# Cross-attention with a state-space scan: row maxima turned by VectorE, and the projection's normalised tile in two buffers

**Profile.** How to read it: one execution, slowest core, us unless ns; L and a number is a source line. 1 busy time by engine, 2 the same in 40 slices (tenths; PEclk the granted TensorE clock), 3 DMA queues, 4 the chain that set the end, 5 groups by cost and what they waited for, 6 DMA issues and landing times.

```text
span 2337.9 us, 35932 instructions
## 1 busy us (share of the span) xinstructions
PE 2267.2 (97%) x14134; PEld 1311.6 (56%) x14134; DVE 1727.7 (74%) x2167; ACT 1117.8 (48%) x1422; POOL 1584.2 (68%) x1039
## 2 busy tenths in 40 slices
PE   8999989999999999999999999999999999998977
PEld 8998854455555545555555555555555555445754
DVE  5865546788888877878888888887888888746835
ACT  3654423544544444545544544544544454451454
POOL 1200026888888888888888888888888888886301
PEclk9999999999999999999999999999999999999978
DMA  6650225676767777767767777767767777787613
GB/s 242 217 180 10 82 72 118 150 159 156 157 154 155 173 168 173 169 153 162 159 153 178 176 172 163 160 159 157 159 152 156 158 155 159 180 183 196 211 63 144
DMA packets 158678, 365.01 MB, mean 156 GB/s; under 512 B 22511, under 2 KB 62063, under 8 KB 157870
## 3 DMA queue, kind: packets, MB, share of 16 engines
q0 software_dynamic: 59904, 218.13, 45.7%
q1 hardware_dynamic: 98606, 144.58, 19.1%
HBM read 95.41 MB, written 49.02 MB: 62 GB/s over the span
## 4 chain that ended last, share of the span: by engine, by line
PE 90%; DMA 3%; DVE 3%; issue 1%; ACT 1%; POOL 1%; SPq 0%; DVEq 0%; ACTq 0%; POOLq 0%
PE ps L1309 31%; PE ps L1182 11%; PE ps L1284 8%; PE ps L1286 8%; PE ps L1288 8%; PE ps L1146 4%; PE ps L1276 4%; PE ps L1164 3%; PE ps L1154 3%; PE ps L1373 3%; DMA acca<-pt 3%; PE ps L1127 1%; PE ps L1319 1%; DVE mx_part L921 1%; PE ps L1430 1%
## 5 line engine op out<-in xcount | busy, mean ns | idle before, releaser
L716 ACT ACTIVATE pt<-ps 128x1024 f32<-128x1024 f32 x800 | 779.3, 1021 | 910.2 <-PE ps L1288 887.3
L921 DVE TENSOR_REDUCE mx_part<-ps 128x2 f32<-128x1024 f32 x768 | 938.2, 1222 | 350.2 <-PE ps L1182 350.2
L534 POOL TENSOR_TENSOR accp<-accp,pt 128x1024 f32<-128x1024 f32 x416 | 1037.6, 2494 | 233.0 <-ACT pt L716 230.6
L1309 PE MATMUL ps<-pt,v 128*64 128x512 f32 x3328 | 807.0, 606 | 0.0
L994 DVE TENSOR_TENSOR ps<-ps,shb 128x1024 f32<-128x1024 f32 x403 | 493.2, 1224 | 50.8 <-PE ps L1288 50.8
L1309 PEld LDWEIGHTS ps<-pt,v 128*64 128x64 f32 x3328 | 202.1, 136 | 345.0 <-issue 335.1
L1182 PE MATMUL ps<-kk,qh 64*128 64x512 f32 x1536 | 349.2, 451 | 10.0 <-DVE mx_part L921 10.0
L1182 PEld LDWEIGHTS ps<-kk,qh 64*128 64x128 f32 x1536 | 143.3, 183 | 367.8 <-DVE mx_part L921 266.1
L1284 PE MATMUL ps<-qh,kk 64*128 64x512 f32 x1664 | 327.8, 390 | 4.4 <-ACT pt L716 4.4
L1286 PE MATMUL ps<-qh,kk 64*128 64x512 f32 x1664 | 328.2, 390 | 0.0
L1288 PE MATMUL ps<-ql,kk 64*128 64x512 f32 x1664 | 327.7, 389 | 0.0
(11 more groups left out here) (154 smaller groups left out, 1922.3 us busy)
## 6 DMA issues: line engine op xcount, KB each, us to landing
acca<-pt POOLq DMA_DIRECT2D x224, 512.0 KB, 4.9
accb<-pt POOLq DMA_DIRECT2D x160, 512.0 KB, 4.7
q_scratch<-kk SPq DMA_DIRECT2D x32, 512.0 KB, 4.4
acca<-accp POOLq DMA_DIRECT2D x32, 512.0 KB, 4.6
o_scratch<-ost SPq DMA_DIRECT2D x32, 512.0 KB, 3.0
og<-o_scratch SPq DMA_DIRECT2D x32, 512.0 KB, 5.7
shb<-m_scratch SPq DMA_DIRECT2D x31, 512.0 KB, 4.1
xs<-x SPq DMA_DIRECT2D x16, 512.0 KB, 6.4
```

What stands on the lines that cost most here:

```text
L534: nc.gpsimd.tensor_tensor(acc[:, :], acc[:, :], pt[n % PT_SLOTS][:, :], ALU.add).then_inc(added_p, 1)
L716: nc.scalar.activation(pt[n % PT_SLOTS][:, :], src, ACT.Exp, scale=SCALE).then_inc(exped, 1)
L921: nc.vector.tensor_reduce(mx_part[:, m % QT, :, m // QT], src, AX_X, ALU.max).then_inc(max_taken, 1)
L1309: ins = mm(ps[HD * h:HD * (h + 1), 6, :], v[:, t, f:f + HD], pt[n % PT_SLOTS][:, h * QB:(h + 1) * QB], start=(t == 0), stop=(t == NT - 1))
```

**Old kernel.**

| what | before |
| --- | --- |
| time, median of 3 runs (lowest to highest) | 2342.01 us (2337.03 to 2344.16) |
| the profiled execution's own time | 2339.71 us |
| its span | 2337.9 us |
| TensorE busy | 2267.2 us (97%) |
| VectorE busy | 1727.7 us (74%) |
| ScalarE busy | 1117.8 us (48%) |
| GpSimd busy | 1584.2 us (68%) |
| chain of waits, by engine | TensorE 90%, DMA 3%, VectorE 3%, ScalarE 1%, GpSimd 1% |
| one step of a unit, from VectorE's first reduction at 1028.75 to the next at 1032.90 | 4.15 us |
| two rounds of the projection in its middle, from transposes at 2180.33 to transposes at 2195.13 | 14.8 us |
| first projection matmul, and first transposes of the projection stage | 2119.89 us, 2164.32 us |
| one layer norm of the projection, from its statistics at 2231.06 to the next addition at 2236.28 | 5.2 us |
| TensorE busy and granted clock, 2150 to 2200 | 47.69 of 50 us, 1.00 |
| TensorE busy and granted clock, 2260 to 2280 | 12.26 of 20 us, 0.59 |

**Reference program.**

```python
x = _layernorm(builder_state, g1, beta1)
base_n = _layernorm(base_state, g1, beta1)
x = residual + _mha(x, base_n, W_qkv, b_qkv, W_o, b_o)   # softmax(q k^T / 8) v, then W_o
residual = x
xn = _layernorm(x, g2, beta2)
U = (xn @ W_in.T + b_in) @ Bmat
def step(s, u_t):
    s = jax.nn.silu(s @ A.T) + u_t
    return (s, s)
_, states = jax.lax.scan(step, zeros, U.transpose(1, 0, 2))
x = residual + jnp.einsum('bth...', states, Cmat)
mod = program_probs.mean(axis=1) @ W_prog.T + b_prog
return x + mod[:, None, :]
```

**Change tried.** The row maxima of units 1 to 31 no longer pass TensorE and ScalarE. VectorE reduces them at one step and turns blocks of 32 x 32 at the next; four stores put the rows in DRAM, one load brings them to `sh`, another to `shb`. The partial maxima have two buffers. Unit 0 keeps the old way. In the projection TensorE runs three projections ahead and no longer five, each addition on VectorE is followed by its own layer norm, the normalised tile `xn` has two buffers, and ScalarE normalises one tile ahead. A few side steps of the last unit's output and of the mean term move by one or two rounds.

```diff
-AHEAD = 5
-LN_SLOTS = 6
+LN_SLOTS = 4
-def turn_step(u):
-    return NJ - M_LEAD if u else NM * NJ // M_FIRST + 1
+def last_step(u):
+    return NJ - M_LEAD - 1 if u else NM * NJ // M_FIRST
...
 # SyncE
             def spread_shift(w):
                 sp.wait_ge(shift_ready, w + 1)
-                sp.dma_start(m_scratch[w % 2], sh[w % 2][0:HD + 1:HD, :].bitcast(F32)).then_inc(sh_stored, 16)
-                sp.wait_ge(sh_stored, 16 * w)
+                rows = m_scratch[w % 2].rearrange("h (t b i) -> b (h t) i", b=4, i=32)
+                for b in range(4):
+                    sp.dma_start(rows[b], shift_row[32 * b:32 * b + 2 * QT, :]).then_inc(sh_stored, 16)
+                sp.wait_ge(sh_stored, 64 * w)
+                sp.dma_start(sh[w % 2][0:HD + 1:HD, :].bitcast(F32), m_scratch[w % 2]).then_inc(sh_loaded, 16)
                 wait(sp, shifted, tiles_added(w - 1))
                 sp.dma_start(shb[w % 2][:, :, :], ...).then_inc(shb_loaded, 16)
...
 # ScalarE
-                    if j == turn_step(u) and u + 1 < UNITS:
-                        shift(u + 1)
...
             def norm2(d):
                 act.wait_ge(ln2_ready, d + 1)
-                wait(act, n2_turned, 2 * d)
+                wait(act, n2_turned, 2 * (d - 1))
                 for t in range(GT):
-                    ins = nc.scalar.activation(xn[:, t], x1(d)[:, t], ACT.Identity,
+                    ins = nc.scalar.activation(xn[:, d % 2, t], x1(d)[:, t], ACT.Identity,
...
+            norm2(0)
             for d in range(X_G):
-                norm2(d)
+                if d + 1 < X_G:
+                    norm2(d + 1)
...
 # VectorE
             def row_max(w):
                 dve.wait_ge(max_taken, NM * (w + 1))
-                wait(dve, max_turned, w)
-                nc.vector.tensor_reduce(mxp[:, :, 0:HD + 1:HD], mx_part[:, :, :, :], AX_X, ALU.max).then_inc(max_ready, 1)
+                if w == 1:
+                    dve.wait_ge(ones_set, 4)
+                nc.vector.tensor_reduce(mx_row[:, :, :], mx_part[w % 2][:, :, :, :].rearrange("p t h k -> p h t k"), AX_X, ALU.max)\
+                    .then_inc(max_ready, 1)
+            def turn_max(w):
+                dve.wait_ge(max_ready, w + 1)
+                nc.vector.tensor_scalar(shift_col[:, 0:2 * QT], mx_row[:, :, :].rearrange("p h t -> p (h t)"), -1.0, None, ALU.mult)\
+                    .then_inc(shift_col_ready, 1)
+                wait(dve, sh_stored, 64 * (w - 1))
+                dve.wait_ge(shift_col_ready, w)
+                nc.vector.transpose(shift_row[:, :], shift_col[:, :].bitcast(F32)).then_inc(shift_ready, 1)
...
-                        if m == NM - 1:
-                            row_max(w)
+                    if j == last_step(u) + 1 and u + 1 < UNITS:
+                        row_max(u + 1)
+                    if j == last_step(u) + 2 and u + 1 < UNITS:
+                        turn_max(u + 1)
...
-            add_x(0)
             for d in range(X_G):
-                if d == 0:
-                    add_x(1)
-                if d > 1:
-                    add_x(d)
-                norm2_scale(d)
+                project(d)   # the addition of tile d, then its layer norm
...
 # TensorE
-                if t == 0:
-                    pe.wait_ge(shift_ready, u + 1)
+                if t == 0 and u == 0:
+                    pe.wait_ge(shift_ready, 1)
+                if t == 0 and u > 0:
+                    pe.wait_ge(sh_loaded, 16 * u)
...
-                    if ahead and j == turn_step(u):
-                        turn_max(u + 1)
...
-            for d in range(AHEAD):
+            for d in range(OG_SLOTS):   # OG_SLOTS is 3
                 project(d, 0)
                 project(d, 1)
             for d in range(X_G):
-                if d + AHEAD < X_G:
-                    project(d + AHEAD, 0)
+                if d + OG_SLOTS < X_G:
+                    project(d + OG_SLOTS, 0)
                 if d > 0 and d % 2 == 0:
                     finish(d // 2 - 1)
-                if d + AHEAD < X_G:
-                    project(d + AHEAD, 1)
+                if d + OG_SLOTS < X_G:
+                    project(d + OG_SLOTS, 1)
                 turn2(d)
```

More of the change, by code:

```diff
@@ L205, in build @@
         mxp = at("mxp", [P, QT, HD + 1], RR + 11776)
-        mx_part = at("mx_part", [P, QT, 2, 7], RR + 12040)
+        mx_row = at("mx_row", [P, 2, QT], 2576)
+        shift_row = at("shift_row", [P, 32], 2624)
+        shift_col = at("shift_col", [P, 32], 2592, F32R)
+        mx_part = [at("mx_part0", [P, QT, 2, 7], RR + 12040), at("mx_part1", [P, QT, 2, 7], RR + 11808)]
         oraw = at("oraw", [P, QB], RR + 12096)
@@ L228, in build @@
         yb = small[:, 24:26]
-        nmr = at("nmr", [P, LN_SLOTS, GT], RR + 11792)
+        nmr = at("nmr", [P, LN_SLOTS, GT], RR + 11784)
         cu = [small[0:SD, 30:31], small[SD:2 * SD, 30:31]]
@@ L244, in build @@
         nt = at("nt", [P, 2, FC, GW], 34320)
-        xn = at("xn", [P, GT, H], 36368)
-        work = at("work", [P, 1024], 37392)
+        xn = at("xn", [P, 2, GT, H], 36368)
+        work = at("work", [P, 1024], 38416)
         s_all = at("s_all", [P, T], 6656)
@@ L272, in build @@
         bound = work[0:SD, 768:768 + NCH]
-        excess = xn[0:SD, 0, 0:NCH]
+        excess = xn[0:SD, 0, 0, 0:NCH]
         u_tokens = u_low.rearrange("p (k c) -> p c k", c=NCH)
@@ L299, in build @@
         max_turned = sem("max_turned"); shift_ready = sem("shift_ready")
-        scored = sem("scored"); sh_stored = sem("sh_stored"); shb_loaded = sem("shb_loaded")
+        scored = sem("scored"); sh_loaded = sem("sh_loaded"); shift_col_ready = sem("shift_col_ready"); sh_stored = sem("sh_stored"); shb_loaded = sem("shb_loaded")
         shifted = sem("shifted"); exped = sem("exped"); pv_done = sem("pv_done")
@@ L472, in _ @@
                 load_x2(d)
-                if d == 8:
+                if d == 6:
                     fold_den(UNITS - 1)
@@ L481, in _ @@
                         sp.dma_start(at_sb[half * SD:(half + 1) * SD, :], a_t).then_inc(mod_loaded, 16)
-                if d == 11:
+                if d == 9:
                     spread_rden(UNITS - 1)
@@ L524, in _ @@
             ins.then_inc(ones_set, 1)
+            pool.wait_ge(k_stored, 32 * C_G)
+            nc.gpsimd.memset(shift_col[:, :].bitcast(F32), 0.0).then_inc(ones_set, 1)
             def add_tile(u, t):
@@ L601, in _ @@
                 add_bias(d)
-                if d == 11:
+                if d == 10:
                     scale_o(UNITS - 1)
-                if d == 13:
+                if d == 12:
                     low_o(UNITS - 1)
@@ L683, in _, with first_shift @@
                     high_k(g, 3)
[L686 to L691, removed]
+            def first_shift():
+                act.wait_ge(max_turned, 1)
+                act.wait_ge(ones_set, 3)
+                nc.scalar.activation(sh[0][0:HD + 1, :],
+                                     ps[0:HD + 1, 7, :], ACT.Copy, scale=-1.0)                    .then_inc(shift_ready, 1)
             def exp_tile(u, t):
@@ L731, in high_o @@
                 nc.scalar.activation(ost[:, 0], oraw[:, :], ACT.Copy).then_inc(o_hi, 1)
-            shift(0)
+            first_shift()
             for u in range(UNITS):
@@ L788, in _ @@
                     take_den(UNITS - 1)
-                if d == 5:
+                if d == 6:
                     high_o(UNITS - 1)
@@ L915, in take_max @@
             def take_max(w, m, i):
-                if m == 0:
-                    wait(dve, max_ready, w)
+                if m == 0 and w == 1:
+                    dve.wait_ge(max_turned, 1)
+                if m == 0 and w > 1:
+                    dve.wait_ge(max_ready, w - 1)
                 dve.wait_ge(max_done, NM * w + (i + 1))
@@ L920, in take_max, with first_row_max @@
                 if m < NM - 2:
-                    nc.vector.tensor_reduce(mx_part[:, m % QT, :, m // QT], src, AX_X, ALU.max).then_inc(max_taken, 1)
+                    nc.vector.tensor_reduce(mx_part[w % 2][:, m % QT, :, m // QT], src, AX_X, ALU.max).then_inc(max_taken, 1)
                 else:
                     a = 2 * (m - (NM - 2))
-                    nc.vector.tensor_reduce(mx_part[:, a:a + 2, :, 6].rearrange("p q h -> p h q"),
+                    nc.vector.tensor_reduce(mx_part[w % 2][:, a:a + 2, :, 6].rearrange("p q h -> p h q"),
                                             src[:, :, 0:2 * TAIL_N].rearrange("p h (q k) -> p h q k", q=2),
                                             AX_X, ALU.max).then_inc(max_taken, 1)
+            def first_row_max():
+                dve.wait_ge(max_taken, NM)
+                nc.vector.tensor_reduce(mxp[:, :, 0:HD + 1:HD], mx_part[0][:, :, :, :], AX_X, ALU.max).then_inc(max_ready, 1)
             def row_max(w):
                 dve.wait_ge(max_taken, NM * (w + 1))
-                wait(dve, max_turned, w)
```

(31 more changed lines are left out.)

**Forecast.** TensorE was taken to bound the kernel in both changed places (busy 97% of the span, 90% of the chain of waits). Gains of 18 us in the attention and 22 in the projection, 40 off 2342, gave 2302 us, range 2286 to 2322.

**Outcome.** Change in run time: +0.81%.

| | before | after |
| --- | --- | --- |
| median (4 runs of each) | 2342.91 us | 2360.69 us |
| ratio of after to before, 95% interval | | 1.0081 (1.0062 to 1.0101) |
| profiled execution's own time | 2339.71 us | 2362.88 us |
| its span | 2337.9 us | 2361.1 us |
| length of a unit of the attention, median | 55.5 us | 56.8 us |

The change made the kernel slower by 18 us, 0.8%. The unit's length is the distance between two `spread_sum` matmuls, one pair in each unit, in the timeline of TensorE. The two ends of the table's last row are also from that timeline, which splits what the chain of waits merges; so 162.0 us stands where the chain's rows give 163.1.

What follows compares the result with a forecast made beforehand.

Steps and rivals of the forecast that it cites:

- near the end of step 10: Attention loop: VectorE turns the row there, in exchange for TensorE's transposes; no time was given for VectorE's instructions.
- What TensorE saved: Attention loop: without four transposes TensorE does 0.59 us less in each of 31 units, 18 us in all.
- The row's trip: Attention loop: row needed some 8 us later; four stores and a load take 4 to 5 us; no wait, or one.
- trips of 11 us behind the accumulating DMAs: Attention loop, slower case: 3 us of waiting in each of 31 units, 93 us, time 2395 us; chance of slower 0.07.
- The projection: Projection stage: 16 - 4 + 12 = 24 us, less about 2 for VectorE's pace, a gain of 22 us.
- Its end: Last projection to the scan: 36.8 us becomes about 20 us with three rounds left and not five, a gain of 16.
- the start: First five projections: 44 us, of which 27 are TensorE's work; normalising each tile at once gives back about 12 us.
- moved transposes: Projection: some 4 us of transposes moved ahead of the end, taken off the gain.
- VectorE's pace: Projection: VectorE's own pace of 7 us a round takes about 2 us off the gain.

**Why the prediction was wrong.**

The forecast was a gain of 40 us, 18 from the attention and 22 from the projection, and 2302 us, with 2286 to 2322 as its range. The kernel came out at 2360.7 us against 2342.9, 18 us slower.

**The main cause.** The new turn negates the row maxima with a VectorE tensor_scalar of 128 x 8 values, and this instruction waits until GpSimd's running addition ends. It took 2.04 us at the median, each of its 31 instances ended 0.02 to 0.05 us after a GpSimd operation, and with the same values negated by a tensor_reduce it took 0.15 us and the kernel 2303.8 us: a ratio to before of 0.9855 instead of 1.0081, some 53 us. TensorE, which bounds the loop, paid for it twice in a unit. In the step of the turn it waited 1.23 us, as VectorE freed the PSUM banks late. The first step of the next unit took 0.57 us more, as the row's spread copy came late: the row was written 1.9 us later, and its trip through DRAM took 9.9 us where it takes 8.4 with the reduction.

**The step that failed** is the one that had VectorE turn the row "near the end of step 10" and gave its instructions no price. The forecast weighed what TensorE would save and how long the row's two trips by DMA are, and put VectorE's own part at nothing. The runs showed 2.04 us for one of these instructions, on an engine with 0.65 us to spare in a step. The rule of the Trainium skill, page "SBUF — State Buffer", section "Who interferes with whom", says that a VectorE tensor_scalar can take the port pair shared with GpSimd and, where GpSimd's instruction started first, fully blocks until that ends; the traces agree, with 2.04 us for the tensor_scalar and 0.15 us for the tensor_reduce of the same values. The trace before showed it too: in the projection's layer norm a tensor_scalar of 2 values took 0.17 us at the median and 1.22 us at the worst, and its two instances above 1 us ended 0.02 and 0.03 us after a GpSimd operation. Its count, duration in ns (min/median/max), first and last start:

```profile
L853 DVE TENSOR_SCALAR small<-small x16: 168/170/1219, 2133.5 to 2248.8; 128x2 int32<-128x2 int32 x16
```

**The blocked VectorE and the late row, apart.** With the negation by a reduction and a tensor_scalar put back behind the written row, where it delays nothing but VectorE, the kernel took 2331.7 us, 27.9 us above the reduction alone (2303.8). The rest, about 24 us by the ratios, came when the same instruction stood ahead of the transpose. It is not all the late row's: the step of the turn was longer too, 5.64 against 5.33 us in the units shown, as VectorE then has the transpose still to do after GpSimd has ended, and the first step of the next unit took 4.71 against 4.16 us. So about a third of it is VectorE held longer, and two thirds are the late copy of the row.

**What TensorE saved** was right in kind, and in its sum partly by luck. Taking the transposes out was put at 0.59 us a unit and 18 us in all. With the negation by a tensor_reduce the unit fell from 55.5 to 54.7 us, as the old step of the turn had taken 4.91 us and a plain one 4.14: 0.77 us, or 24 us in 31 units. But some units had waits of their own, for accumulating DMAs and for the spread row, and the first projection matmul came 16.8 us earlier than before (2119.8 to 2103.0). That kernel gained 34 us in all, of the 40 that were forecast.

**The row's trip.** The forecast gave the row some 8 us until it is needed, put the four stores and a load at 4 to 5 us of them, and expected no wait but perhaps in the first unit. In the kernel after the trip took 9.9 us at the median, with the spread of the row over the partitions in it, and VectorE waited in 30 units, 23.7 us in all. With the reduction it took 8.4 us (3.6 for the stores, 0.5 for the load's issue, 4.2 for the spread), 1.3 us less than VectorE left it, and VectorE waited in 4 units. So no wait in nearly all units holds for a row written on time. The way in which the forecast saw the change fail, trips of 11 us behind the accumulating DMAs and 3 us of waiting a unit, was not the way it failed.

**The projection** was forecast at 22 us. By the traces it gave 17.0 us, and alone on the kernel before it gave 14.5 us (10 to 19). Its end behaved as foreseen: the last projection matmul to the scan shrank from 35.6 to 19.8 us. The term that was mis-sized is the start, put at a gain of 12 us before 4 us of moved transposes and 2 us for VectorE's pace came off, a net 6 us: from the first to the last projection matmul 126.4 us became 125.2. The 12 rest on a misreading, that the 44 us up to the first transposes held five projections and 27 us of TensorE's work, and so 17 us of waits. They held six, and TensorE was busy for 35.0 of 44.5 us, so that there were only 9.5 us of waits to give back. The change gave back 4.6 of them. The first tile's layer norm, which the second tile's addition now has to wait for, took 8.5 us, and 2.3 us of it were one tensor_scalar of 2 values that ended with a GpSimd addition: the main cause was at work here too. The moved work was 2.9 us and not 4 (TensorE busy 113.7 and then 116.6 us from the first to the last projection matmul), and the waits behind the start grew by 0.5 us. In the middle VectorE's additions came into the chain at 15.5 to 15.7 us for two rounds, against TensorE's 14.8 and the 7 us a round that the forecast gave VectorE.

**What to carry to other kernels.**

Price every new instruction of an engine in the surroundings in which it will run, not by its size, and do not leave one out because it is small. Look in the trace for the longest instance of the same kind of instruction, and at what GpSimd did then: 8 values cost 2 us here on an engine that had only 0.65 us to spare in a step. Where VectorE is to do small work in SBUF beside a busy GpSimd, a reduction with its negation did in 0.15 us what a tensor_scalar did in 2.04 us. A gain read from the busiest engine holds only if the engines that free its buffers stay on time.

**What the runs showed of the hardware.**

- A tensor_scalar of 128 x 8 float32 values from SBUF to SBUF waited for a running GpSimd tensor_tensor: 2042 ns at the median in one kernel and 1666 ns in another, each time to within 0.05 us of that operation's end. In the last unit the operation running was a shorter one, and the time 626 and 252 ns. One of 128 x 2 int32 values took 2.29 us beside a GpSimd addition of 2.40 us, and 0.17 us at the median.
- A tensor_reduce of the same 8 values (148 to 155 ns) and a 32 x 32 block transpose of 128 x 32 values (211 to 215 ns) ran under such a GpSimd tensor_tensor without waiting, in all 31 units of the two kernels with the reduction.
- Four stores of 1 KB and their landing took 4.5 us at the median of the units in the kernel after and 3.6 us with the reduction, against 1.6 us for one store of 4 KB before.
